# A perceiver block on one core: the first group's maxima in two pairs of PSUM banks, and a new order of the work ahead of the first scores

## The chip, the core and the metric

The kernel runs on one core of one Trainium2 chip. Its time is the device time of one execution in microseconds, and smaller is better. The engines are TensorE (PE in the profile, its weight loads PEld), VectorE (DVE), ScalarE (ACT), GpSimd (POOL) and SyncE (SP), which issues most DMAs. PSUM, where TensorE writes its results, has eight banks of 512 float32 columns.

## The reference

```
x = x + xattn(layernorm(x), ctx)      # 16 heads of 16; 4 x 256 queries, 4 x 4096 context rows of 192
x = x + window_attn(layernorm(x))     # half window 32
x = x + moe_ffn(layernorm(x))         # 16 banks, the best 2 of each token
# xattn:
score = einsum('bhqd,bhkd->bhqk', q, k) * scale
attn  = softmax(score, axis=-1)
out   = einsum('bhqk,bhkd->bhqd', attn, v) @ wo.T + bo
```

Only the cross attention, xattn, matters here. Its softmax needs the maximum of each query's 4096 scores.

## The kernel before

The cross attention is worked off in 16 groups: four batches, and in each four groups of four heads. Every group has two passes over its 4096 keys. The first pass computes scores with the queries on PSUM's partitions, and VectorE takes the maximum over each bank of 512 (`max_pair` on TensorE, `max_one` on VectorE). `max_end` makes the group's negated maximum from the 64 partial ones and splits it into three bfloat16 parts, and a small job `neg` writes these as rows next to the queries. The second pass computes the scores again with the keys on the partitions and the maximum already subtracted (`scores`); ScalarE takes the exponential, and TensorE weighs the values with it (`weigh`, two steps later).

A group has KT = 32 steps, all groups together STEPS = 512. The first pass runs LEAD = 36 steps ahead of the second: at step n TensorE issues `scores(n)`, the pair `max_pair(n + 36)`, the weighing of step n - 2, and then the side jobs of that step. Steps -36 to -1 hold no scores: here they are called the lead. Pair m is step m - 36's pair. All orders are written by hand: each engine's program runs the same loop over n and issues its own part of each job.

Side jobs are `k` (the projection of 1024 context rows to keys for four heads: 24 matmul records), `v` (256 rows to values for all heads), `turn1` (transposes of the normalized tokens of batches 1 to 3), `q` (their queries) and `neg`. Where the side jobs of the lead stand is the table `FIRST_AT`, from step to job; the first `FIRST_V` values' jobs stand ahead of the lead. Two pairs of banks, 0 and 1, 2 and 3, serve scores and side jobs in turn, so a job waits until ScalarE has emptied the job two places earlier (`bank_pair`). The maxima have banks 4, 5, 6 in a ring (`M_BANKS`): pair m writes banks (2m) % 3 and (2m + 1) % 3 of them and waits for 2m - 1 reductions, that is, until the first bank of pair m - 1 is reduced. Bank 7 (`O_BANK`) takes the weighed values.

Keys and queries are multiplied in single float32r passes: each is split into a high and a low part, and DMAs scatter the parts into 51 rows of `keys` and `queries`, of which some hold ones. The first keys come in two halves: the first is split by VectorE (`split_first`), the second by GpSimd (`split_next`), and each half is scattered by six DMAs of SyncE (`scatter_pair`; semaphores `ld_first`, `ld_k[0]`). Later keys are split by GpSimd (`split_keys`) and scattered by twelve DMAs (`scatter_k`). A `k` job's emptying on ScalarE waits until the pieces of the job before have landed, since both use `key_f`. The ones are written in advance by ScalarE, VectorE and GpSimd (`key_ones` and a memset).

Ahead of the lead TensorE runs some matmuls without use (`warm`), transposes the first batch's tokens (`first_rows`), makes their queries (`first_queries`), and then projects the first keys (`keys_of(0, 0)` and `keys_of(0, 1)`).

Of the kernel before, what the change touches and what calls it, by code (L numbers as in the profile page):

```python
# [7 lines left out]
F32 = mybir.dt.float32  # L8
# [8 lines left out]
P = 128  # L17
# [65 lines left out]
FIRST_V = 5  # L83
FIRST_AT = {-36: ("k", 1), -32: ("turn1", 0), -28: ("turn1", 1), -20: ("k", 2), -18: ("q", 0), -14: ("q", 1), -8: ("k", 3)}
FIRST_AT.update((n, ("v", 0, FIRST_V + j)) for j, n in enumerate((-34, -30, -26, -24, -22, -16, -12, -10, -6, -4, -2)))
# [4 lines left out]
M_BANKS = (4, 5, 6)  # L90
W_BANKS = (4, 5)
# [44 lines left out]
S_NO = {job: n for n, job in enumerate(S_JOBS)}  # L136

# [55 lines left out]
def build(nc, a, out, scratch):  # L193
    ctx = ExitStack()
    with ctx:
# [8 lines left out]
        def bank(i, n=1):  # L204
# [174 lines left out]
        dve_ozero, dve_rows1, pe_turn1, act_turn1, pe_q, act_q, pool_qh, pool_q, pool_bias = semaphores(  # L379
            "dve_ozero", "dve_rows1", "pe_turn1", "act_turn1", "pe_q", "act_q", "pool_qh", "pool_q",  # L380
            "pool_bias")
        pool_kones, dve_kones, act_kones, dve_warm, pool_vones, pool_qzero = semaphores(
            "pool_kones", "dve_kones", "act_kones", "dve_warm", "pool_vones", "pool_qzero")
# [49 lines left out]
        def load_q(e, g):  # L433
# [5 lines left out]
            for s in range(3):  # L439
# [10 lines left out]
        def _(e):  # L450
# [5 lines left out]
            def keys_of(f, part=None):  # L456
# [4 lines left out]
                if f == 2:  # L461
                    e.wait_ge(ld_wk, 48)
# [42 lines left out]
            def first_queries(m):  # L505
                if m == 0:
                    e.wait_ge(ld_wq, 32)
                    e.wait_ge(act_turn1, 1)
# [5 lines left out]
            def turn_rows(k):  # L514
                job = ("turn1", k)
                bank_pair(job)
                e.wait_ge(dve_rows1, TT)
# [14 lines left out]
            def max_pair(m):  # L532
# [13 lines left out]
                if m:  # L546
                    e.wait_ge(dve_max, 2 * m - 1)
                for i in range(2):
                    e.matmul(bank(M_BANKS[(2 * m + i) % 3]), queries[g % 3][64 * i:64 * i + STK, hh, qt * P:(qt + 1) * P],  # L549
# [241 lines left out]
            def early(j):  # L791
                dst = bank(M_BANKS[j % 2])
                if j == 0:
                    e.wait_ge(ld_b, 16 * 7)
                    e.wait_ge(dve_max, 2 * STEPS)
# [14 lines left out]
            warm(9)  # L810
            e.wait_ge(ld_const, 16)
            first_rows()
            warm(1)
            first_queries(0)
            e.wait_ge(ld_wk, 32)
            keys_of(0, 0)
            keys_of(0, 1)
# [232 lines left out]
        def _(e):  # L1050
            def first_rows():
                e.wait_ge(pe_turn1, 1)
                e.activation(xT1[:, :, 0:SEQ], bank(M_BANKS[0]).rearrange("p (k t) -> p k t", k=KE), ACT.Copy).then_inc(
                    act_turn1, 1)

# [86 lines left out]
            e.dma_start(wk[:, 1:], a["wkT"][:, 1:]).then_inc(ld_wk, 16)  # L1142
            e.wait_ge(ld_const, 16)
            e.activation(inverse[:, 0:P], identf, ACT.Exp)
            key_ones(0)
# [935 lines left out]
```

## Time and profile before

| | us |
|---|---|
| median of 3 runs | 1302.41 (1301.56 to 1303.14) |
| profiled execution | 1312.36 |
| its span | 1310.5 |
| start, to the first score pair | 28.82 |
| lead, to the scores of step 0 | 64.40 |
| steps 0 to 12, to the scores of step 13 | 24.36 |
| from there to the end | 1192.92 |
| TensorE busy, of the span | 1239.9 |
| VectorE busy | 872.2 |
| ScalarE busy | 710.5 |

The stretches are cut at starts of TensorE's instructions. The granted clock is the share of TensorE's full clock of 2.4 GHz that was granted; 0.50 is its lower level, 1.2 GHz.

### The profile page before, as it was taken

What the parts mean: (1) busy time and instruction counts of PE and PEld (TensorE: products, weight loads), DVE (VectorE), ACT (ScalarE), POOL (GpSimd) and SP (SyncE); (2) the same over time, 40 slices, a digit from 0 to 9 for tenths busy, and PEclk for the clock granted to TensorE, in tenths of its full rate; (3) what the DMA queues carried; (4) which work ended last, traced back from release to release, by engine and by line L of the source; (5) the groups of instructions that cost most, each with busy time, mean ns of one, the idle gap of its engine ahead of it and who ended that gap; (6) DMA issues with size and microseconds to landing.
All of it is one profiled execution on the core that took longest, in us unless ns stands there. A gap on an engine that the chain in (4) does not pass through costs nothing.

```text
span 1310.5 us, 29502 instructions
## 1 busy us (share of the span) xinstructions
PE 1239.9 (95%) x12126; PEld 705.9 (54%) x12126; DVE 872.2 (67%) x1701; ACT 710.5 (54%) x929; POOL 261.7 (20%) x255
## 2 busy tenths in 40 slices
PE   7779999999999999999999999999999988899994
PEld 4444444455544455544445554444556567677774
DVE  6777888776688877678886768893355775233233
ACT  4236777766677767667776667877433321121120
POOL 5141121111121221111211111202012232222220
PEclk8898999999999999999999999999999987999998
DMA  8473457333357344345563333511000006999983
GB/s 222 74 101 46 60 116 133 56 50 56 49 80 172 53 74 63 59 59 106 113 88 56 55 50 56 77 22 50 8 2 2 2 33 234 398 407 396 395 342 112
DMA packets 47685, 148.32 MB, mean 113 GB/s; under 512 B 16816, under 2 KB 20928, under 8 KB 39616
## 3 DMA queue, kind: packets, MB, share of 16 engines
q1 hardware_dynamic: 43664, 135.56, 44.0%
q0 software_dynamic: 2304, 6.29, 1.6%
q10 hardware_dynamic: 1584, 4.59, 0.9%
q8 instruction: 96, 1.57, 0.6%
q14 instruction: 37, 0.30, 0.1%
HBM read 87.68 MB, written 5.24 MB: 71 GB/s over the span
## 4 chain that ended last, share of the span: by engine, by line
PE 88%; ACT 3%; DVE 3%; issue 2%; DMA 2%; POOL 1%; SPq 0%; ACTq 0%; DVEq 0%; POOLq 0%
PE psum L589 21%; PE psum L571 15%; PE psum L549 11%; PE psum L470 7%; PE psum L487 7%; PE psum L1006 5%; PE psum L1034 4%; ACT wts L1084 2%; PE psum L1000 2%; PE psum L1031 2%; PE psum L661 2%; DVE part_max L1311 1%; PE psum L781 1%; PE psum L655 1%; PE psum L695 1%
## 5 line engine op out<-in xcount | busy, mean ns | idle before, releaser
L1311 DVE TENSOR_REDUCE part_max<-psum 128x1 f32<-128x512 f32 x1024 | 656.0, 685 | 181.1 <-PE psum L549 179.5
L1084 ACT ACTIVATE wts<-psum 128x1024 f32<-128x1024 f32 x512 | 516.1, 1023 | 97.8 <-PE psum L571 96.7
L589 PE MATMUL psum<-wts,vals 128*17 128x256 f32 x4096 | 319.3, 387 | 0.0
L571 PE MATMUL psum<-queries,keys 51*128 51x256 f32 x2048 | 261.0, 333 | 7.9 <-ACT wts L1084 7.0
L571 PEld LDWEIGHTS psum<-queries,keys 51*128 51x128 f32 x2048 | 158.3, 186 | 201.7 <-issue 143.2
L549 PE MATMUL psum<-keys,queries 51*128 51x512 f32 x1024 | 230.0, 445 | 25.0 <-DVE part_max L1311 14.9
L589 PEld LDWEIGHTS psum<-wts,vals 128*17 128x17 f32 x4096 | 69.7, 95 | 121.6 <-issue 98.4
L549 PEld LDWEIGHTS psum<-keys,queries 51*128 51x128 f32 x1024 | 97.9, 186 | 42.3 <-DVE part_max L1311 28.3
L1727 POOL CAST key_high<-key_low 128x1024 fp32r<-128x1024 f32 x31 | 32.1, 1037 | 407.0 <-ACT key_low L1091 402.7
L487 PE MATMUL psum<-wv,ctx_in 64*128 64x256 f32 x768 | 100.2, 396 | 0.0
L470 PE MATMUL psum<-ctx_in,wk 64*64 64x512 f32 x768 | 94.0, 614 | 0.0
L1250 ACT ACTIVATE hid<-psum,b1s 128x128 f32<-128x128 f32 (+1 forms) x124 | 31.7, 351 | 111.9 <-PE psum L1006 74.7
L487 PEld LDWEIGHTS psum<-wv,ctx_in 64*128 64x128 f32 x768 | 71.6, 190 | 27.9 <-issue 16.8
L1097 ACT ACTIVATE vals<-psum 128x512 f32<-128x512 f32 x64 | 38.3, 598 | 83.3 <-PE psum L487 83.3
L1091 ACT ACTIVATE key_low<-psum,bk 128x1024 f32<-128x1024 f32 x31 | 34.6, 1115 | 90.1 <-PE psum L470 90.1
L1729 POOL TENSOR_TENSOR key_low<-key_low,key_high 128x1024 fp32r<-128x1024 f32 x31 | 73.6, 2375 | 2.6
L1773 POOL TENSOR_TENSOR o_norm<-o_raw,inverse 128x256 f32<-128x256 f32 x15 | 11.0, 735 | 268.7 <-ACT inverse L1118 268.7
L1006 PE MATMUL psum<-xTt,w1s 128*128 128x128 f32 x544 | 63.6, 275 | 0.4 <-DVE xTt L1669 0.4
L1006 PEld LDWEIGHTS psum<-xTt,w1s 128*128 128x128 f32 x544 | 62.2, 192 | 0.6 <-issue 0.6
L1034 PE MATMUL psum<-w2s,hid 128*128 128x256 f32 x272 | 62.1, 382 | 0.0
L1689 DVE TENSOR_SCALAR hid<-psum,b1s 128x128 f32<-128x128 f32 (+1 forms) x124 | 30.5, 313 | 47.2 <-PE psum L1006 44.1
L1034 PEld LDWEIGHTS psum<-w2s,hid 128*128 128x128 f32 x272 | 50.4, 190 | 11.9 <-issue 5.7
(239 smaller groups left out, 969.7 us busy)
## 6 DMA issues: line engine op xcount, KB each, us to landing
keys<-key_high SPq DMA_DIRECT2D x256, 128.0 KB, 4.3
w1s<-in_W SPq DMA_DIRECT2D x31, 1024.0 KB, 9.4
w2s<-in_W SPq DMA_DIRECT2D x31, 1024.0 KB, 10.5
keys<-key_low SPq DMA_DIRECT2D x128, 128.0 KB, 6.1
ctx_in<-in_ctxT SPq DMA_DIRECT2D x12, 768.0 KB, 8.6
ctx_in<-in_ctxT ACTq DMA_DIRECT2D x4, 768.0 KB, 10.5
queries<-query_high SPq DMA_DIRECT2D x64, 32.0 KB, 4.5
queries<-query_low SPq DMA_DIRECT2D x32, 32.0 KB, 4.8
```

The lines of the kernel that those rows point to most:

```text
L470: t = e.matmul(bank(S_BANKS[S_NO["k", f] % 2] + odd)[64 * i:64 * i + 64], wk[rows, g % NG, r * 64:(r + 1) * 64], ctx_in[rows, c // 2 + i, ...
L487: m = e.matmul(bank(first + odd)[:, 0:EMB], ctx_in[rows, p, at:at + P], wv[rows, r], start=(r == 0), stop=(r == CB - 1))
L549: e.matmul(bank(M_BANKS[(2 * m + i) % 3]), queries[g % 3][64 * i:64 * i + STK, hh, qt * P:(qt + 1) * P], keys[64 * i:64 * i + STK, hh, slo ...
L571: m = e.matmul(bank(S_BANKS[S_NO["s", n] % 2] + i)[:, hh * SEQ:(hh + 1) * SEQ], keys[64 * i:64 * i + STK, hh, c, at:at + P], queries[g % 3 ...
L589: i = e.matmul(bank(O_BANK)[32 * j:32 * j + VW, 0:SEQ], vals[:, t, h * VW:(h + 1) * VW], wts[n % NW][:, j * SEQ:(j + 1) * SEQ], start=(t = ...
L1006: i = e.matmul(dst[:, q * P:(q + 1) * P], w1s[w[0]][:, k, hc * P:(hc + 1) * P], xTt[j % 2][:, k], start=(k == 0), stop=(k == KE - 1))
L1034: i = e.matmul(dst, hid[j % 2][:, hc], w2s[w[0]][:, hc], start=(hc == 0), stop=(hc == HC - 1))
L1084: i = e.activation(wts[n % NW], s_bank(job, 2), ACT.Exp, scale=QSCALE)
L1091: i = e.activation(key_f.rearrange("p c k -> p (c k)"), s_bank(job, 2), ACT.Identity, bias=bk[:, hg:hg + 1])
L1097: i = e.activation(vals[:, t:last + 1:CH // P].rearrange("p t (h w) -> p t h w", w=VW)[:, :, :, 0:HD], s_bank(job, 2).rearrange("p (t h w) ...
L1311: e.reduce_max(part_max[g % 2][:, hq, c:c + 1], bank(M_BANKS[n % 3]), AX_X).then_inc(dve_max, 1)
L1729: e.tensor_tensor(key_low, key_f, key_high.bitcast(F32), ALU.subtract).then_inc(pool_low, 1)
```

## The change

1. The maxima of the lead, pairs 0 to 35, use banks 4 and 5 and banks 6 and 7 in turn (`LEAD_BANKS`). One VectorE instruction, `max_both`, reduces both banks of a pair. Pair m waits until pair m - 2 is reduced. From pair 36 on banks and instructions are as before. The clearing of bank 7 moves to VectorE's step 0, behind the lead's last reduction. `maxed(n)` counts the reductions in the new way.
2. TensorE's order ahead of the lead is now: `warm`, the first half of the first keys, the transposes of the first tokens, the second half, both queries' matmuls, three values' jobs instead of five. VectorE instead of ScalarE copies the transposed tokens.
3. The lead's side jobs stand at other steps; four values' jobs stand at steps 1, 3, 5 and 7.
4. GpSimd instead of VectorE normalizes the tokens of batches 1 to 3.
5. ScalarE alone writes the ones that VectorE's memset and GpSimd's second one wrote; five pairs of these writes stand in the lead (`ONES_AT`), and `scatter_k` waits for those it needs.
6. `bq` is loaded ahead of `wq`. The first group's query loads are split: four are issued by ScalarE, two by SyncE behind the first keys' scatter. The second group's query loads and four small loads move from ahead of the lead to SyncE's step -32.

```diff
-FIRST_V = 5
-FIRST_AT = {-36: ("k", 1), -32: ("turn1", 0), -28: ("turn1", 1), -20: ("k", 2), ...
+FIRST_V = 3
+FIRST_AT = {-35: ("k", 1), -29: ("turn1", 0), -28: ("turn1", 1), -25: ("q", 0), ...
+ONES_AT = {-33: 14, -27: 16, -21: 0, -15: 2, -11: 4}
+LEAD_BANKS = (4, 6)
+def maxed(n):
+    return n // 2 + 1 if n < 2 * LEAD else n + 1 - LEAD
...
             def max_pair(m):
-                if m:
-                    e.wait_ge(dve_max, 2 * m - 1)
+                if m > LEAD:
+                    e.wait_ge(dve_max, maxed(2 * m - 2))
+                elif m > 1:
+                    e.wait_ge(dve_max, m - 1)
                 for i in range(2):
-                    e.matmul(bank(M_BANKS[(2 * m + i) % 3]), queries[g % 3]...
+                    e.matmul(bank(LEAD_BANKS[m % 2] + i if m < LEAD else M_BANKS[(2 * m + i) % 3]), queries[g % 3]...
...
             e.wait_ge(dve_warm, 1)
-            warm(9)
+            warm(10)
+            e.wait_ge(ld_wk, 32)
+            keys_of(0, 0)
             e.wait_ge(ld_const, 16)
             first_rows()
-            warm(1)
+            keys_of(0, 1)
             first_queries(0)
-            e.wait_ge(ld_wk, 32)
-            keys_of(0, 0)
-            keys_of(0, 1)
             first_queries(1)
...
             e.activation(inverse[:, 0:P], identf, ACT.Exp)
-            key_ones(0)
-            first_rows()
-            key_ones(2)
+            key_ones(slot(4))
+            e.wait_ge(ld_wk, 32)
+            first_keys(0)
             e.wait_ge(ld_wq, 32)
             first_queries(0)
-            key_ones(4)
-            e.wait_ge(ld_wk, 32)
-            first_keys(0)
             first_keys(1)
+            load_q(e, 0, (0, 2))
             first_queries(1)
             for j in range(FIRST_V):
                 empty(("v", 0, j))
+            key_ones(slot(6))
...
+                if n in ONES_AT:
+                    key_ones(ONES_AT[n])
...
+            def first_turned():
+                e.wait_ge(pe_turn1, 1)
+                e.tensor_copy(xT1[:, :, 0:SEQ], bank(M_BANKS[0]).rearrange("p (k t) -> p k t", k=KE)).then_inc(dve_turn1, 1)
+            def max_both(m):
+                g, u = divmod(m, KT)
+                c, j = divmod(u, GH)
+                e.wait_ge(pe_max, 2 * m + 2)
+                e.tensor_reduce(part_max[g % 2][:, j::GH, c], bank(LEAD_BANKS[m % 2], 2).rearrange("p (b c) -> p b c", b=2),
+                                AX_X, ALU.max).then_inc(dve_max, 1)
...
-            e.memset(bank(O_BANK), 0.0).then_inc(dve_ozero, 1)
-            for rows, landed in ((range(BT), ld_tok0), (range(BT, TT), ld_tok1)):
...
-                apply(xn1, rows, dve_rows1)
-                if rows[0] == 0:
-                    e.memset(keys[:, :, slot(4):slot(8)].bitcast(F32), 1.0).then_inc(dve_kones, 1)
-                    split_first()
+            apply(xn1, first, dve_rows1)
+            first_turned()
+            split_first()
+            e.wait_ge(ld_tok1, 16)
+            statistics(rest)
+            root(rest, dve_root1)
...
+                if n == 0:
+                    e.wait_ge(dve_max, LEAD)
+                    e.memset(bank(O_BANK)[:, 0:SEQ], 0.0).then_inc(dve_ozero, 1)
                 if m < STEPS:
-                    max_one(m, 0)
-                    max_one(m, 1)
+                    if m < LEAD:
+                        max_both(m)
+                    else:
+                        max_one(m, 0)
+                        max_one(m, 1)
...
-            key_ones(8, 2)
             split_next()
+            e.wait_ge(dve_root1, 1)
+            for i in range(BT, TT):
+                e.tensor_scalar(xn1[:, i], x[:, i], mv[:, i, 0:1], rstd[:, i:i + 1],
+                                ALU.subtract, ALU.mult).then_inc(pool_rows1, 1)
...
             def scatter_k(f):
+                if f < 5:
+                    e.wait_ge(act_kones, (4, 8, 12, 14)[f - 1])
...
+            e.dma_start(bq, a["bq"]).then_inc(ld_wq, 16)
             e.dma_start(wq, a["wqT"]).then_inc(ld_wq, 16)
-            e.dma_start(bq, a["bq"]).then_inc(ld_wq, 16)
...
-            load_q(e, 0)
             e.wait_ge(pool_kones, 1)
             for part in range(2):
                 e.wait_ge((dve_firsth, dve_firstl)[part], 1)
                 scatter_pair(0, 0, part, ld_first)
+            load_q(e, 0, (1,))
...
             for n in range(-LEAD, STEPS):
+                if n == 4 - LEAD:
+                    load_q(e, 1)
+                    for dst, src in ((lsel, "lsel"), (wo, "woT"), (bv, "bv"), (bo_bc, "bo")):
+                        e.dma_start(dst, a[src]).then_inc(ld_w, 16)
```

TensorE's start, first before, then after: `vals` are the matmuls without use, `ctx_in,wk` the keys' projection, `identf,xn_92` the transposes, `xT_93,wq` the queries, `wv,ctx_in` values, and `keys,queries_70` the score pairs of the first group.

```order
L494 MATMUL psum<-vals 128x256 x9
L501 MATMUL psum<-identf,xn_92 128x128 x4
L494 MATMUL psum<-vals 128x256
L510 MATMUL psum<-xT_93,wq 128x256 x2
L470 MATMUL psum<-ctx_in,wk 64x512 x12
L510 MATMUL psum<-xT_93,wq 128x256 x2
L487 MATMUL psum<-wv,ctx_in 128x256 x30
L549 MATMUL psum<-keys,queries_70 128x512 x2
L470 MATMUL psum<-ctx_in,wk 64x512 x12
```

```order
L503 MATMUL psum<-vals 128x256 x10
L479 MATMUL psum<-ctx_in,wk 64x512 x6
L510 MATMUL psum<-identf,xn_92 128x128 x4
L479 MATMUL psum<-ctx_in,wk 64x512 x6
L519 MATMUL psum<-xT_93,wq 128x256 x4
L496 MATMUL psum<-wv,ctx_in 128x256 x18
L560 MATMUL psum<-keys,queries_70 128x512 x4
L479 MATMUL psum<-ctx_in,wk 64x512 x12
```

The projection's first half stands ahead of the transposes, two values' jobs fewer stand ahead of the pairs, and two pairs instead of one stand ahead of the first k job.

VectorE around the first group's maxima, before and after (`part_max_84` and `part_max_85` are the partial maxima of the first and second group, `neg_max` and `neg_parts` the end of the group, `xn_92` the normalized tokens).

```order
L1294 TENSOR_SCALAR xn_92<-x,mv,rstd 128x256 x6
L1311 TENSOR_REDUCE part_max_84<-psum 128x1 x64
L1315 TENSOR_REDUCE neg_max<-part_max_84 128x8
L1319 CAST neg_parts<-neg_max 128x8
L1321 TENSOR_TENSOR neg_rest<-neg_max,neg_parts 128x8
L1323 CAST neg_parts<-neg_rest 128x8
L1325 TENSOR_TENSOR neg_parts<-neg_rest,neg_parts 128x8
L1311 TENSOR_REDUCE part_max_85<-psum 128x1 x64
```

```order
L1319 TENSOR_REDUCE part_max_84<-psum 128x2 x32
L1333 TENSOR_REDUCE neg_max<-part_max_84 128x8
L1337 CAST neg_parts<-neg_max 128x8
L1339 TENSOR_TENSOR neg_rest<-neg_max,neg_parts 128x8
L1341 CAST neg_parts<-neg_rest 128x8
L1343 TENSOR_TENSOR neg_parts<-neg_rest,neg_parts 128x8
L1319 TENSOR_REDUCE part_max_85<-psum 128x2 x4
L1480 MEMSET psum 128x256
L1329 TENSOR_REDUCE part_max_85<-psum 128x1 x56
```

36 instructions with two results each stand where 72 with one stood, the clearing of bank 7 stands behind them, and the six normalizations are gone from VectorE.

TensorE about step 0, before and after (`queries_70,keys` are scores of the first group, `keys,queries_71` pairs of the second, `wts_66` to `wts_69` weighings of steps 0 to 3).

```order
L571 MATMUL psum<-queries_70,keys 128x256 x4
L549 MATMUL psum<-keys,queries_71 128x512 x2
L589 MATMUL psum<-wts_66,vals 17x256 x4
L589 MATMUL psum<-wts_67,vals 17x256 x4
L571 MATMUL psum<-queries_70,keys 128x256 x4
L549 MATMUL psum<-keys,queries_71 128x512 x2
```

```order
L582 MATMUL psum<-queries_70,keys 128x256 x4
L560 MATMUL psum<-keys,queries_71 128x512 x2
L600 MATMUL psum<-wts_66,vals 17x256 x4
L600 MATMUL psum<-wts_67,vals 17x256 x4
L496 MATMUL psum<-wv,ctx_in 128x256 x6
L582 MATMUL psum<-queries_70,keys 128x256 x4
L560 MATMUL psum<-keys,queries_71 128x512 x2
```

These are steps 3 and 4: a values' job stands between them now, as it does behind steps 1, 5 and 7.

## Rows read from the trace of the kernel before

**Rows 1.** Busy time by stretches: length, then each engine's busy time, granted clock, DMA.

```profile
28.82:93.22 64.40, 50.69 (x312) 28.04 (x314) 46.57 (x78) 13.94 (x20) 20.64 (x17) 0.90 0.56 86
93.22:117.58 24.36, 22.37 (x192) 9.85 (x188) 17.98 (x28) 13.79 (x14) 0.00 (x0) 0.79 0.21 29
117.58:1310.50 1192.92, 1145.85 (x11512) 653.83 (x11508) 788.89 (x1545) 668.73 (x878) 223.25 (x218) 0.98 0.46 113
```

**Rows 2.** Chain of work that ended last, 0 to 35 us: start, duration, what.

```profile
13.43 3.42 PE psum L470 x18
...
18.08 1.39 DVE key_high L1300
...
22.69 6.09 DMA keys<-key_low
...
28.82 0.79 PE psum L549 x2
29.61 5.33 PE psum L470 x24
```

**Rows 3.** DMA issues from 1.60 to 1.68 us: count, size, us to landing.

```profile
ctx_in<-in_ctxT ACTq DMA_DIRECT2D x1, 768.0 KB, 7.6
```

**Rows 4.** Waits, 28.8 to 93.3 us: waiting, released by, us, times, longest.

```profile
DVE part_max L1311 <- PE psum L549: 17.3, 14, 4.6
```

**Rows 5.** Timeline of VectorE: start, duration, instructions merged with their count.

```profile
88.23 0.22 DVE L1315 TENSOR_REDUCE neg_max<-part_max 128x8 f32<-128x64 f32 x1
...
89.32 3.85 DVE L1311 TENSOR_REDUCE part_max<-psum 128x1 f32<-128x512 f32 x6
...
118.35 19.21 DVE L1311 TENSOR_REDUCE part_max<-psum 128x1 f32<-128x512 f32 x30 [2.70 <-PE psum L549]
```

**Rows 6.** Chain in the lead: a v, a k and a q job.

```profile
53.34 1.30 PE psum L487 x12
...
59.05 2.78 PE psum L470 x24
...
63.49 2.78 PE psum L528 x8
```

**Rows 7.** Busy time by stretches, the granted clock is third from the end.

```profile
28.80:35.00 6.20, 6.18 (x28) 1.72 (x28) 2.00 (x5) 0.00 (x0) 0.00 (x0) 0.50 0.78 124
...
42.00:45.30 3.30, 3.15 (x16) 1.99 (x12) 1.61 (x4) 0.53 (x1) 0.00 (x0) 0.51 1.02 129
...
52.30:93.20 40.90, 31.41 (x216) 18.09 (x218) 31.54 (x53) 9.39 (x14) 17.25 (x15) 1.00 0.46 66
...
96.70:106.90 10.20, 9.83 (x66) 4.23 (x66) 6.22 (x10) 4.54 (x5) 0.00 (x0) 0.50 0.13 19
```

**Rows 8.** Groups of instructions, shapes apart: shapes and count, busy us, mean ns.

```profile
L1311 DVE TENSOR_REDUCE part_max<-psum 128x1 f32<-128x512 f32 x1024 | 656.0, 685 | 181.1 <-PE psum L549 179.5
L1349 DVE TENSOR_REDUCE neg_max<-psum 128x4 f32<-128x640 f32 x32 | 26.4, 823 | 36.9 <-PE psum L661 36.9
...
L1856 POOL TENSOR_SCALAR xn<-x,mv,rstd 128x256 f32<-128x256 f32 x4 | 4.8, 1211 | 0.0
```

**Rows 9.** Chain behind the lead: starts of scores of steps 5, 6, 8, 9, and a later v.

```profile
103.06 0.73 PE psum L571 x4
...
105.20 0.73 PE psum L571 x4
...
108.42 0.43 PE psum L571 x4
...
109.70 0.43 PE psum L571 x4
...
529.71 1.50 PE psum L487 x12
```

**Rows 10.** Timeline: GpSimd's split of the second keys, SyncE's last issues of them.

```profile
36.19 1.04 POOL L1727 CAST key_high<-key_low 128x1024 fp32r<-128x1024 f32 x1 [10.56 <-ACT key_low L1091]
...
42.38 2.51 SPq L1902 DMA_DIRECT2D keys<-key_low  x4
```

## What I predicted

> **What bounds the kernel now.** I read the busy time by stretches first [rows 1]. From the scores of step 13 (117.58 us) to the end TensorE is busy for 1145.85 of 1192.92 us, and nothing that the change touches lies there. So whatever is won before 117.58 arrives at the end in full, and the question is how much shorter the first 117.58 us become. They have three parts: the start (0 to 28.82, the first score pair), the lead (64.40 us, 36 pairs with the side jobs between them) and steps 0 to 12 (24.36 us).
>
> The start is a chain of single events [rows 2]. The first half of the keys' projection runs from 13.43 to 16.85, VectorE casts it at 18.08, the pieces are scattered by DMA, the last of them is under way for 6.09 us, and 10.74 us after the cast the first pair runs at 28.82. The context tile that the projection reads had landed 7.6 us after its issue between 1.60 and 1.68, at 9.3 [rows 3]: the projection stood behind the queries' transposes and matmuls in TensorE's order, not behind its data.
>
> In the lead VectorE is busy for 46.57 of 64.40 us [rows 1] and waits 17.3 us for TensorE's pairs [rows 4]. Its work is 72 reductions of one bank; thirty in a row take 19.21 us, 0.640 each, 1.28 for a pair [rows 5]. The waits come from the side jobs: a values' job (v) takes TensorE 1.30 us, a keys' job (k) or a queries' job (q) 2.78 [rows 6]. With three banks in a ring TensorE writes the next pair only when the first bank of the last one is reduced, so what a job takes beyond about one reduction is lost on VectorE. The granted clock adds to it: 0.50, that is 1.2 GHz, from 28.8 to 35.0, where TensorE had waited for the keys, again from 42.0 to 45.3 and from 96.7 to 106.9, where it had run only pairs and scores at VectorE's pace; in 52.3 to 93.2 it is at 2.4 GHz [rows 7]; over the whole lead it averages 0.90 [rows 1]. The first k job took 5.33 us for that [rows 2].
>
> **The change part by part.** *Start.* The projection's first half can run at 9.3. With the 3.42 us of its row it ends at 12.7. Before the cast come now the four transposes and VectorE's copy of their 512 columns, priced like a reduction of as many, 0.69 [rows 8]; with as much for the transposes the cast is at 14.0 instead of 18.08, 4.1 us earlier. Behind the cast the order is the same six scatters, so I keep 10.74 us and put the first pair at 24.7. Bounds: all of the first half at 1.2 GHz costs 2.6 more, a first half at 2.4 GHz throughout 0.8 less: 1.5 to 4.9 us won. The four query loads moved to ScalarE's queue, bq ahead of wq, and the memsets of ones that leave VectorE and GpSimd and stand on ScalarE later cost nothing here: ScalarE has 13.94 us of work in the 64.40 us lead [rows 1], so the five pairs of writes of ones fit between its emptyings. If that cover were gone, each late emptying would hold TensorE's job two places later.
>
> *Reductions.* No row shows a reduction over 1024 elements in two banks. The nearest is one over 640 elements in two banks, 823 ns, against 685 for 512 in one [rows 8]: 1.08 ns an element, so 685 + 512 x 1.08 = 1.24 alone. In a row one overlap of 45 ns goes off (685 against 640), 1.19 a pair. The other ends are 1.15, both fixed parts saved, and 1.28, nothing saved. 36 x 1.19 = 42.8 us, where 36 x 1.28 = 46.1 stood.
>
> *Two pairs of banks.* TensorE may now write pair m as soon as pair m-2 is reduced. A job of J us behind pair m delays VectorE only if 0.33 (the pair) + J + 0.5 (the next pair, both banks) exceeds two reductions, 2.38; the 0.33 and 0.5 are estimates: the first pair, at 1.2 GHz, took 0.79 [rows 2], so at 2.4 GHz some 0.4 and the way to VectorE. A v at 1.30 gives 2.13: its wait is gone, nine times. A k or q at 2.78 leaves 1.25; for k2, k3, q0 and q1 5.0. The first k has two pairs ahead of it and costs 1.1 at 2.4 GHz. With 0.5 for the first pair, 0.5 for the two transposes in neighbouring steps, and 1.1 for the end of the group's maxima (88.23 to 89.32 [rows 5]) the sum is 42.8 + 1.1 + 5.0 + 1.1 + 0.5 + 0.5 = 51.0; step 0's scores stand some 0.6 ahead of the last reduction's end: 50.4. Before it TensorE waits for the keys again, so I take the first k at 1.2 GHz as in the row, 2.5 more: 52.9 against 64.40, 11.5 us won. Bounds: 14.0 plus 1.4 (reductions of 1.15) = 15.4, and 8.3 (1.28).
>
> The Trainium skill (Perfetto Trace Analysis, section Optimizing Scalar/DVE Operations) says that grouping helps a saturated engine, and that one which is not saturated but causes bubbles elsewhere is better served by smaller instructions. By that rule this stage, with VectorE at 46.57 of 64.40, is on the wrong side; the two pairs of banks are what brings it to the other, since VectorE would then work 43.9 of 52.9. The result by the rule is the third rival.
>
> *Steps 0 to 12.* Four v jobs move behind step 0. TensorE's step is 1.28 (108.42 to 109.70), a v there takes up to 1.50 (529.71) [rows 9]. 13 x 1.28 = 16.6, less two of 13 weighings that lie behind step 12, 1.1, plus four v at 1.40, 5.6, plus 2.7 for k4 and 0.3 for the memset that now stands on VectorE at step 0: 24.1 at 2.4 GHz. The row of before has 24.36, in which steps 3 to 7 ran at 2.14 a step (103.06 to 105.20 [rows 9]) at 1.2 GHz, 4.4 us lost. So the moved jobs cost what the clock gives back, if the v jobs at -1, 1 and 3 hold it up: 0.2 won; if they do not, 4.2 lost.
>
> *Sum.* 4.1 + 11.5 + 0.2 = 15.8. The profiled execution took 1312.36 with a span of 1310.5, some 10 us over the median of 1302.41; I carry the difference over as it is: 1296.6 for a profiled run, 1286.6 for the median.
>
> **The rivals.** *The clock falls again* (1292.7): at steps 3 to 7 as before, 4.4, and once more in the lead for some 3.4 us, 1.7. For it: stretches of three pairs alone behind q0 and q1 look like those ahead of the falls in [rows 7]. Against it: v jobs stand where the longest fall was. *The second keys come late* (1289.6). GpSimd now normalizes six tiles at 1.21 us, 7.3 [rows 8], ahead of k1's split. Before, that split began at 36.19 and its last scatter was issued at 44.89 [rows 10]; with 6.1 in flight the keys were there 14.8 later. I estimate the split at 33 and the landing at 48, and pair 16 asks for it at 47 to 50; 3 us are its price. *VectorE's merge brings nothing* (1291.1): at 1.28 a pair 3.2 us, and 0.22 at each of six waits because both banks must be there, 1.3. The two-bank row speaks against it. *The transfers, not the order, set the first pair* (1290.7): the keys land at 28.8 whatever stands ahead, 4.1. Against it, the scatters' data come from the chain of [rows 2]. *Slower* (1312): TensorE at 1.2 GHz through the whole lead, since with v hidden it runs 0.33 in 1.19 us in free steps. A v then leaves 0.66 + 2.6 + 1.0 - 2.38 = 1.9, nine times 17, and each of four k and q 3.5 more, 14; of these 31 the first stretch is counted already, 28 in all on 1284.1. It decides from about 60% of the lead at the lower level; before, the lead's mean of 0.90 [rows 1] is a fifth at 0.50.
>
> **How the numbers follow.** Forecast 0.48 (1286.6, by its own bounds 1282 to 1290), clock 0.20, late keys 0.10, no merge gain 0.10, transfers 0.08, slower 0.04. The best ends together (4.9, 15.4, 0.5) give 1281.6; the worst that I keep (1.5 at the start, the clock rival) about 1295.4. These are the range. Within 0.2%, 2.6 us, which is about what a measurement of this kernel can tell from no change, lies only a mixture of several rivals: faster 0.92, same 0.04, slower 0.04.
>
> **What would show it.** The first pair at 24 to 25.5 us and the cast at about 14; a two-bank reduction of 1.2 us; waits of VectorE in the lead near 7 instead of 17.3, none behind v; step 0's scores at about 77.6 instead of 93.22; step 13's at about 102; a granted clock near 1.0 from pair 4 on. Wrong would be: a pair 16 that waits for a DMA, a clock of 0.5 behind step 3, a pair that starts at 28, or a time after step 13 that differs from 1192.9 by more than 2 us.

## The result and the profile after

The changed kernel takes 1296.89 us in the median of 5 runs (1295.75 to 1298.34), the kernel before 1302.41 in the same comparison. The ratio is 0.9963, with a 95% interval of 0.9947 to 0.9979. It is faster by some 5 us. The time is 10.3 us above the forecast of 1286.6, and 1.5 us above the top of its range, about 1295.4.

The profiled execution of the changed kernel took 1298.09, 1.2 over its median. The third row of this table is a second profile of the unchanged kernel before, taken later (first experiment). It is set beside the others because it changes what there is to explain.

| us | first pair | lead | steps 0 to 12 | scores of step 13 | rest | span |
|---|---|---|---|---|---|---|
| before, as predicted from | 28.82 | 64.40 | 24.36 | 117.58 | 1192.92 | 1310.5 |
| forecast, from that profile | 24.7 | 52.9 | 24.1 | 101.7 | 1192.9 | 1294.6 |
| before, second profile | 27.45 | 64.35 | 20.45 | 112.25 | 1192.55 | 1304.8 |
| after | 27.51 | 53.96 | 24.27 | 105.74 | 1190.56 | 1296.3 |

Busy time by stretches, after; these answer to [rows 1]. Columns: stretch, length, then busy time of PE, PEld, DVE, ACT and POOL, granted clock, DMA share, GB/s.

```profile
0.00:27.51 27.51, 18.42 (x92) 11.63 (x93) 11.39 (x46) 10.11 (x13) 14.91 (x19) 1.00 0.85 257
27.51:81.47 53.96, 45.45 (x290) 24.64 (x290) 42.01 (x41) 22.17 (x27) 26.48 (x24) 0.91 0.66 102
81.47:105.74 24.27, 23.57 (x243) 13.09 (x240) 17.55 (x28) 15.36 (x18) 0.00 (x0) 1.00 0.14 19
105.74:1296.30 1190.56, 1144.18 (x11512) 653.04 (x11508) 789.14 (x1545) 668.77 (x878) 223.44 (x218) 0.98 0.47 114
```

The lead is 53.96 us long and VectorE is busy for 42.01 of it. Steps 0 to 12 hold TensorE for 23.57 of 24.27 us, at full clock: there is no wait left in them that a better order could take out, only jobs.

The start, chain of work that ended last, after ([rows 2]): start, duration, what.

```profile
1.68 7.32 DMA ctx_in<-in_ctxT
...
9.13 2.79 PE psum L479 x12
...
13.24 0.62 DVE key_high L1306
...
17.32 8.65 DMA keys<-key_low
25.98 1.54 issue
27.51 0.76 PE psum L560 x4
28.27 4.34 PE psum L479 x24
```

The projection starts at 9.13, and the cast of the keys at 13.24 is 0.8 ahead of the forecast. But the last piece of the first keys, issued at 17.32, is under way for 8.65 us, where [rows 2] have 6.09, and another 1.54 us pass before the first pair. The DMA issues of 20.6 to 21.1 us (columns: count, size, us to landing) show what fills these: the last of the four query loads on ScalarE's queue, begun at 20.4, took 7.0 and so landed at 27.4, 0.1 us ahead of the first pair. The first pair waits for the queries (`ld_q`) as well as for the keys.

```profile
queries<-query_high ACTq DMA_DIRECT2D x1, 32.0 KB, 7.0
```

The lead, groups with shapes apart, 27.51 to 81.47 us, after ([rows 4, 8]): shapes and count, busy us, mean ns, idle time before them and what ended it.

```profile
L1319 DVE TENSOR_REDUCE part_max<-psum 128x2 f32<-128x1024 f32 x36 | 41.9, 1219 | 15.3 <-PE psum L560 15.2
```

A two-bank reduction is 1.219 us long. In a row it takes less, on VectorE's timeline ([rows 5]):

```profile
33.11 9.35 DVE L1319 TENSOR_REDUCE part_max<-psum 128x2 f32<-128x1024 f32 x8 [2.70 <-PE psum L560]
...
70.74 5.75 DVE L1319 TENSOR_REDUCE part_max<-psum 128x2 f32<-128x1024 f32 x5 [1.43 <-PE psum L560]
```

That is 1.17 and 1.15 a pair, where 1.19 was forecast. VectorE waits 15.2 us for pairs; 4.0 of these belong to the first pair, so 11.2 remain, where about 7 were forecast. In the one profile whose clock never falls in the lead (six values ahead, below) VectorE waits 12.0 us, 4.9 of them for the first pair, and 7.1 remain. So the granted clock says why; it is the third number from the end ([rows 7]).

```profile
27.51:31.00 3.49, 3.49 (x20) 1.28 (x24) 2.36 (x2) 0.00 (x0) 3.49 (x4) 0.58 0.02 7
...
48.00:51.50 3.50, 2.87 (x16) 1.08 (x18) 2.90 (x3) 0.00 (x0) 0.00 (x0) 0.58 0.82 235
62.00:65.50 3.50, 3.50 (x20) 2.83 (x18) 2.55 (x3) 0.60 (x1) 3.50 (x4) 0.53 1.08 138
66.00:105.70 39.70, 36.45 (x346) 20.58 (x344) 31.38 (x44) 21.93 (x27) 7.54 (x9) 1.00 0.37 53
```

TensorE has its lower level, 1.2 GHz, three times in the lead: from the first pair on, at k2, and at two v jobs. From 66 us to step 13 it keeps 2.4 GHz. Behind step 0 a v job shows in TensorE's timeline as an extra 1.2 us between two scores (L582 scores, L496 the v job):

```profile
87.68 1.57 PE L496 MATMUL psum<-wv,ctx_in 64*128 64x256 f32 x12
88.89 0.59 PE L582 MATMUL psum<-queries,keys 51*128 51x256 f32 x4
...
90.20 0.50 PE L582 MATMUL psum<-queries,keys 51*128 51x256 f32 x4
```

### The profile page after: what moved, and what is told of

Same layout as the page of the kernel before. It is cut to its first block, busy times and chain, and to the rows that moved or that the text cites. A ratio compares the mean times of both kernels' runs of the same rounds, so it can differ in the third digit from the quotient of the medians.

```text
span 1296.3 us, 29473 instructions
## 1 busy us (share of the span) xinstructions
PE 1231.6 (95%) x12126; PEld 702.4 (54%) x12126; DVE 860.1 (66%) x1659; ACT 716.4 (55%) x936; POOL 264.8 (20%) x260
## 4 chain that ended last, share of the span: by engine, by line
PE 87%; DVE 4%; ACT 3%; issue 2%; DMA 2%; POOL 1%; SPq 0%; ACTq 0%; DVEq 0%; POOLq 0%
PE psum L600 21%; PE psum L582 15%; PE psum L560 10%; PE psum L479 7%; PE psum L496 6%; PE psum L1016 5%; PE psum L1044 4%; ACT wts L1089 2%; PE psum L1010 2%; PE psum L1041 2%; PE psum L672 2%; DVE part_max L1319 2%; PE psum L792 1%; PE psum L666 1%; PE psum L628 1%
## 5 line engine op out<-in xcount | busy, mean ns | idle before, releaser
L1329 DVE TENSOR_REDUCE part_max<-psum 128x1 f32<-128x512 f32 x952 | 609.7, 685 | 163.9 <-PE psum L560 162.5
L582 PE MATMUL psum<-queries,keys 51*128 51x256 f32 x2048 | 260.6, 333 | 8.4 <-ACT wts L1089 7.0
L582 PEld LDWEIGHTS psum<-queries,keys 51*128 51x128 f32 x2048 | 157.6, 185 | 200.0 <-issue 141.6
L560 PE MATMUL psum<-keys,queries 51*128 51x512 f32 x1024 | 225.8, 439 | 18.6 <-DVE part_max L1319 8.4
L496 PE MATMUL psum<-wv,ctx_in 64*128 64x256 f32 x768 | 99.9, 393 | 2.2 <-ACT vals L1102 2.1
L496 PEld LDWEIGHTS psum<-wv,ctx_in 64*128 64x128 f32 x768 | 70.5, 188 | 31.5 <-issue 17.6
L479 PEld LDWEIGHTS psum<-ctx_in,wk 64*64 64x64 f32 x768 | 27.7, 136 | 54.0 <-issue 52.5
## 6 DMA issues: line engine op xcount, KB each, us to landing
ctx_in<-in_ctxT ACTq DMA_DIRECT2D x4, 768.0 KB, 10.7
```

Of the source, the lines that this page charges most:

```text
L479: t = e.matmul(bank(S_BANKS[S_NO["k", f] % 2] + odd)[64 * i:64 * i + 64], wk[rows, g % NG, r * 64:(r + 1) * 64], ctx_in[rows, c // 2 + i, ...
L496: m = e.matmul(bank(first + odd)[:, 0:EMB], ctx_in[rows, p, at:at + P], wv[rows, r], start=(r == 0), stop=(r == CB - 1))
L560: e.matmul(bank(LEAD_BANKS[m % 2] + i if m < LEAD else M_BANKS[(2 * m + i) % 3]), queries[g % 3][64 * i:64 * i + STK, hh, qt * P:(qt + 1) ...
L582: m = e.matmul(bank(S_BANKS[S_NO["s", n] % 2] + i)[:, hh * SEQ:(hh + 1) * SEQ], keys[64 * i:64 * i + STK, hh, c, at:at + P], queries[g % 3 ...
L1329: e.reduce_max(part_max[g % 2][:, hq, c:c + 1], bank(M_BANKS[n % 3]), AX_X).then_inc(dve_max, 1)
```

## The experiments

Each ratio is against runs of the kernel before on the same chip in the same session.

| run | median us | ratio | 95% interval |
|---|---|---|---|
| the change | 1296.89 | 0.9963 | 0.9947 to 0.9979 |
| before again | 1303.75 | 0.9992 | 0.9975 to 1.0008 |
| pairs only | 1296.35 | 0.9936 | 0.9914 to 0.9959 |
| order only | 1311.43 | 1.0055 | 1.0035 to 1.0076 |
| single reductions | 1296.97 | 0.9946 | 0.9926 to 0.9965 |
| values late, pairs only | 1299.98 | 0.9972 | 0.9956 to 0.9988 |
| old table | 1295.91 | 0.9930 | 0.9913 to 0.9947 |
| six values ahead | 1289.79 | 0.9906 | 0.9882 to 0.9930 |
| six values, queries first | 1289.34 | 0.9897 | 0.9873 to 0.9920 |
| queries first | 1294.51 | 0.9927 | 0.9905 to 0.9948 |
| filled wait | 1298.65 | 0.9963 | 0.9947 to 0.9980 |
| late loads | 1303.08 | 0.9993 | 0.9980 to 1.0007 |
| combined | 1304.19 | 1.0004 | 0.9988 to 1.0020 |

### Was the profile of before like the other executions?

No edit.

> The kernel before, unchanged, with a new profile. Theory A: the one profiled execution on which the prediction rests (1312.36) was some 10 us longer than the others because TensorE had the lower clock in stretches that most executions do not have; then this profile ends near 1302, the scores of step 13 stand at 107 to 109 us instead of 117.58, and the stretch from there to the end is again 1192.9 within 1. Rival B: the first 117.58 us are the same in every execution and the 10 us lie behind step 13; then step 13 stands at 117.6 again and the rest takes about 1183. Time against the kernel before: ratio 1.000 by both.

Busy time by stretches of this second profile:

```profile
27.45:91.80 64.35, 50.62 (x313) 28.35 (x314) 46.71 (x78) 13.95 (x20) 20.66 (x17) 0.90 0.58 88
91.80:112.25 20.45, 18.27 (x193) 8.49 (x190) 17.91 (x28) 13.78 (x14) 0.00 (x0) 1.00 0.25 35
112.25:1304.80 1192.55, 1145.86 (x11512) 653.80 (x11508) 789.51 (x1545) 668.76 (x878) 223.50 (x218) 0.98 0.46 113
```

Theory A holds in part. The lead (64.35) and the rest (1192.55) repeat within 0.4 us, but steps 0 to 12 take 20.45 us at a granted clock of 1.00, where [rows 1] have 24.36 at 0.79. So the long fall behind step 3 is not in every execution of this kernel. Nor is it peculiar to the first profile: three runs below have the same jobs at steps 0 to 12, and their profiles show such a fall too (pairs only 23.06 us, old table 23.52, combined 23.01). Step 13 stands at 112.25, outside the 107 to 109 expected: this execution (1306.62) is itself 2.9 over its median of 1303.75, and the times of the unchanged kernel spread over some 10 us. This spread goes with the clock: in 67 other executions of it the mean granted clock lies between 0.973 and 0.983, 0.978 in the median. The four at 0.973 and 0.974 took 1307.2 to 1309.7 us, those at 0.982 and 0.983 took 1298.4 to 1302.2. The profile that the prediction used has 0.972 and 1312.36, this second one 0.977.

### The pairs of banks alone, and the order alone

Pairs only, on the kernel before (the reductions and the clearing of bank 7 move with it):

```diff
-                if m:
-                    e.wait_ge(dve_max, 2 * m - 1)
+                if m > LEAD:
+                    e.wait_ge(dve_max, maxed(2 * m - 2))
+                elif m > 1:
+                    e.wait_ge(dve_max, m - 1)
```

> The kernel before with the two pairs of banks and the two-bank reductions alone (clearing of bank 7 moved to step 0 as it must be); start, order of jobs and loads as before. Theory A (the first pair, the k and q jobs and 36 reductions are what a usual execution pays in the lead): 36 x (1.28 - 1.16) = 4.3 from the merge and some 0.6 at each of four k and q jobs, 2.4, so 6 to 7 us: 1295.5 to 1296.5, that is, the pairs are all of the gain. Rival B (the order gives a third or more): 1299 or above.

1296.35: theory A. The banks and the reductions bring all that the whole change brings. Stretches of the lead and of steps 0 to 12:

```profile
27.44:80.47 53.03, 44.94 (x313) 26.79 (x314) 43.71 (x43) 13.84 (x20) 20.69 (x17) 0.97 0.68 105
80.47:103.53 23.06, 20.84 (x194) 9.38 (x190) 18.26 (x29) 13.66 (x14) 0.00 (x0) 0.85 0.27 36
```

The lead is 11.3 shorter than in the second profile of before, with all eleven v jobs in it. Some of that is the clock (0.97 against 0.90); the medians of that session differ by 7.3. In steps 0 to 12 this execution had the clock's fall (0.85).

Order only is the changed kernel with the ring back:

```diff
-                    if m < LEAD:
-                        max_both(m)
-                    else:
-                        max_one(m, 0)
-                        max_one(m, 1)
+                    max_one(m, 0)
+                    max_one(m, 1)
```

> The changed kernel with the maxima in the old ring of three banks and one reduction per bank; the new start, order and loads stay. Theory A: the start gives 1.3, the four v jobs out of the lead give about 1, the same four behind step 0 cost 5.6, and a usual execution of before has no low clock at steps 3 to 7 that could be won back: 1305 to 1306, slower than before. Rival B (the low clock of steps 3 to 7 is in every execution of before, and the moved v jobs take it away, 4.4): 1301 to 1302.

1311.43, slower than before by 0.55%, and by more than either theory said. Its stretches:

```profile
25.16:94.98 69.82, 54.12 (x289) 28.07 (x290) 46.81 (x77) 22.16 (x27) 26.68 (x24) 0.81 0.56 84
94.98:119.24 24.26, 23.71 (x243) 13.05 (x240) 17.34 (x28) 15.36 (x18) 0.00 (x0) 1.00 0.01 2
```

Steps 0 to 12 cost 24.26 as theory A had it. The lead became longer, 69.82 at a clock of 0.81, with fewer jobs in it than before. That the low clock is the cause was not tried by itself.

### The merge of two reductions into one

```diff
-                e.wait_ge(pe_max, 2 * m + 2)
-                e.tensor_reduce(part_max[g % 2][:, j::GH, c], bank(LEAD_BANKS[m % 2], 2)...
+                for i in range(2):
+                    e.wait_ge(pe_max, 2 * m + 1 + i)
+                    r = e.reduce_max(part_max[g % 2][:, j + GH * i, c:c + 1], bank(LEAD_BANKS[m % 2] + i), AX_X)
+                r.then_inc(dve_max, 1)
```

> The changed kernel with two one-bank reductions for each pair of the lead; the two pairs of banks, the order and the loads stay. Theory A: VectorE sets the pace of most of the lead, so each pair costs the 0.12 us again that the merge saved (1.28 against 1.16 in a row): 36 x 0.12 = 4.3, 1301. Rival B: TensorE's side jobs set it (the lead holds about 44 us of TensorE work at 2.4 GHz, against 42 of reductions), and only the rows of pairs without a job count: 1 to 2 us, 1298 to 1299.

1296.97: less than either theory, no difference from the change. Its lead, and the group of its reductions there:

```profile
26.87:78.27 51.40, 42.23 (x289) 23.64 (x290) 43.98 (x76) 22.59 (x28) 26.55 (x24) 0.97 0.70 108
```

```profile
L1320 DVE TENSOR_REDUCE part_max<-psum 128x1 f32<-128x512 f32 x71 | 43.4, 681 | 10.5 <-PE psum L560 10.3
```

VectorE works a little longer (43.98 against 42.01 us) and waits less (10.3 against 15.2). The clock differs between the two executions too (0.97 against 0.91), so the waits are not the merge's doing alone; but in the medians its 3.2 us do not show. The two pairs of banks are the gain, not the single instruction. (Two pairs without the merge were tried with the new order only.)

### What a values' job costs behind step 0

On the pairs alone, the last four v jobs of the lead go behind step 0:

```diff
-... enumerate((-34, -30, -26, -24, -22, -16, -12, -10, -6, -4, -2)))
+... enumerate((-34, -30, -26, -24, -22, -16, -12, 1, 3, 5, 7)))
```

> The kernel before with the two pairs of banks alone (1296.35), and the last four values' jobs of the lead moved to steps 1, 3, 5 and 7. Theory A (in the lead a values' job is hidden behind the reductions, behind step 0 it costs 0.95): 3.8 more, 1300. Rival B (in the lead it costs as much, since TensorE's jobs set the pace there too, or the moved jobs keep the clock up at steps 1 to 5): 1296 to 1297.5.

1299.98 against 1296.35, 3.6 us more (the intervals of the two ratios just overlap): theory A. This execution took 27.04 us for steps 0 to 12 at a clock of 0.88. Its fall lies between 77.5 and 88.0 us (0.51 there), so it begins ahead of the moved jobs. The last v job before them stands at step -12 here and at -1 in the change, so this does not try whether the change's jobs hold the clock up. In all six profiles with the change's jobs about step 0 (the change, order only, single reductions, queries first, late loads, filled wait) steps 0 to 12 have 1.00 and take 24.25 to 24.42 us.

```profile
81.32:108.36 27.04, 25.77 (x240) 14.73 (x236) 18.41 (x29) 14.99 (x17) 0.00 (x0) 0.88 0.23 31
```

The old table of jobs on the changed kernel:

```diff
-FIRST_V = 3
+FIRST_V = 5
-FIRST_AT = {-35: ("k", 1), -29: ("turn1", 0), ...
+FIRST_AT = {-36: ("k", 1), -32: ("turn1", 0), ...
```

> The changed kernel with the side jobs at the places of the kernel before (five values' jobs ahead of the lead, eleven in it, none behind step 0). Theory A: four values' jobs behind step 0 cost 3.8 (24.27 for steps 0 to 12 against 20.45 in the second profile of the kernel before, where the clock did not fall) and almost nothing where they stood (the pairs alone with the old order have a lead of 53.03, the change 53.96): 1293. Rival B: without them the clock falls at steps 1 to 5 as in the profile of the pairs alone (23.06 for steps 0 to 12): 1296 to 1297, no gain.

1295.91, between the two and not told apart from the change. Steps 0 to 12 did have the fall:

```profile
82.54:106.06 23.52, 21.43 (x192) 9.65 (x188) 18.02 (x28) 13.62 (x14) 0.00 (x0) 0.82 0.23 30
```

And a new wait came into the lead; the chain:

```profile
39.76 7.32 DMA keys<-key_low
47.08 0.04 issue
47.13 0.80 PE psum L560 x2
47.92 5.33 PE psum L479 x24
```

Pair 16 waited 3.00 us for the second keys, whose last piece took 7.32 to land, and the k job behind that wait ran at the lower clock, 5.33 instead of 2.81. In the change k1 stands one step later and its keys were in time.

Six v jobs ahead of the lead, in the gap in which TensorE waits for the keys and queries, and one of the four behind step 0:

```diff
-FIRST_V = 3
+FIRST_V = 6
-... enumerate((-32, -30, -27, -14, -12, -7, -5, -3, -1, 1, 3, 5, 7)))
+... enumerate((-32, -30, -27, -14, -12, -7, -5, -3, -1, 1)))
```

> The changed kernel with six values' jobs ahead of the lead instead of three; of the four behind step 0 one stays, at step 1. TensorE has nothing to do from about 23.7 to 27.5 us there. Theory A (a values' job behind step 0 costs about 0.95, one in that gap nothing): steps 0 to 12 take 21.4 instead of 24.27, 2.9 won: 1294.0; if TensorE's clock stays up at the first k job too, 1.7 more. Rival B (without the jobs the clock falls at steps 3 to 7, and three jobs more hold the first pair up): 1296 to 1297.

1289.79, ratio 0.9906 (0.9882 to 0.9930): better than both kernels, and more than theory A with its clock bonus. All stretches:

```profile
0.00:28.78 28.78, 23.69 (x128) 16.06 (x129) 11.60 (x46) 10.49 (x15) 15.74 (x20) 1.00 0.83 247
28.78:78.51 49.73, 40.87 (x288) 22.65 (x290) 41.81 (x41) 23.58 (x29) 25.51 (x23) 1.00 0.71 109
78.51:98.99 20.48, 19.78 (x206) 9.71 (x202) 17.53 (x28) 14.08 (x15) 0.00 (x0) 1.00 0.18 24
98.99:1286.70 1187.71, 1140.16 (x11512) 650.30 (x11508) 789.38 (x1545) 668.82 (x878) 223.35 (x218) 0.99 0.46 114
```

The first pair is 1.3 later than after the change, but steps 0 to 12 are back at 20.48: the v job left at step 1 costs nothing there, so the other three had cost the 3.8. And the lead is 49.73 at a clock of 1.00 throughout. TensorE is busy for 23.69 us ahead of the first pair instead of 18.42.

### The clock at the first keys' job

Twenty matmuls without use between the last v job and the first pair:

```diff
+            e.wait_ge(act_q, KE)
+            for _ in range(20):
+                e.matmul(bank(LEAD_BANKS[1])[:, 0:SEQ], wq[:, 0, 0:P], xT1[:, 0, 0:SEQ], start=True, stop=True)
```

> The changed kernel with 20 matmuls of 256 columns without use on TensorE between the last values' job and the first pair, where it has nothing to do. Theory A (the fall of the clock from 28 to 31 us follows from that idle time and costs the first k job 1.7): the first k takes 2.8 instead of 4.4 and 1295.2. Rival B (the next fall only comes earlier or later, or the matmuls hold the first pair up): 1297 to 1298.

TensorE's timeline and the lead's stretch:

```profile
22.00 10.51 PE L833 MATMUL psum<-xT,wq 128*128 128x256 f32 x40
32.44 0.73 PE L560 MATMUL psum<-keys,queries 51*128 51x512 f32 x4
```

```profile
32.44:83.86 51.42, 42.58 (x289) 23.09 (x290) 41.81 (x41) 22.15 (x27) 20.74 (x17) 0.97 0.69 105
```

The filling was too long (10.51 us) and held the first pair up by 4.9, so the time is no better: 1298.65, as rival B had it. But the first k job then takes 2.81 us (it was 4.41), and the lead is 2.5 shorter. The fall is not gone, it came earlier, inside the filling:

```profile
22.00:25.50 3.50, 3.50 (x11) 2.84 (x10) 0.17 (x1) 2.48 (x3) 3.12 (x3) 0.53 1.06 159
```

The single reductions have the change's start without the filling; there too the fall lies at 21.9 to 25.3 us and the first k takes 2.81. So this run does not show that the filling keeps the clock up. Over all profiles the idle time and the fall go together with one exception: in the eight in which TensorE had waited 3.0 to 5.5 us just ahead of the first pair, the first k took 4.0 to 5.4 us in seven and 2.81 in pairs only; in the other six, with 0 to 2.1 us of waiting, it took 2.81.

### What sets the first pair

Queries first:

```diff
-            keys_of(0, 1)
             first_queries(0)
+            keys_of(0, 1)
...
-            first_keys(1)
             load_q(e, 0, (0, 2))
+            first_keys(1)
```

> The changed kernel with the queries' first projection ahead of the second half of the keys, and ScalarE's four query loads ahead of its emptying of that half. Theory: the first pair (27.51) waited for the last of these loads, issued at 20.4 with 7.0 us to its landing; now they are issued about 2 us earlier and the keys' pieces (landed at 25.98) come last: first pair at 26.0 to 26.3, 1.2 to 1.5 us won, 1295.5. Rival: the 1.5 us behind the keys' landing belong to something else, the first pair stays at 27.5 and the time at 1296.9.

The first pair came at 28.81, neither at 26 nor at 27.5: now the last piece of the keys took 9.9 us, to 27.29, and the last of SyncE's query loads, begun at 18.9, took 9.8, to 28.7.

```profile
keys<-key_low SPq DMA_DIRECT2D x1, 128.0 KB, 9.9
...
queries<-query_low SPq DMA_DIRECT2D x1, 32.0 KB, 9.8
```

So the theory had the right transfers and the wrong one of them last. The first pair starts 0.1 us behind the landing of the last query load in this profile, in that of the change, and in four more: order only (load begun at 18.46, 6.6 us; first pair 25.16), single reductions (20.17, 6.6; 26.87), six values (20.53, 8.2; 28.78) and late loads (below). With the old start it follows the keys instead, 0.04 us behind their last piece (28.78 and 28.82 in [rows 2]).

The median is 2.4 below the change's, with intervals that just overlap; the first pair of its profile doesn't explain it. The same edit on the kernel with six v jobs:

> The same with the queries' first projection ahead of the second half of the keys, and ScalarE's four query loads ahead of its emptying of that half. Theory A: the queries' loads no longer come last, first pair about 1 earlier: 1293.0. Rival B: the pieces of the keys and the loads share the same transfers and the first pair varies between 24.5 and 29 whatever the order: as the run before, 1294, within 1.

1289.34 against 1289.79: rival B in time, no difference.

Two loads moved out of the start:

```diff
-            e.dma_start(wk[:, 1:], a["wkT"][:, 1:]).then_inc(ld_wk_rest, 16)
...
-            e.dma_start(x[:, BT:], a["x"][:, BT:]).then_inc(ld_tok1, 16)
...
             load_q(e, 0, (1,))
+            e.dma_start(x[:, BT:], a["x"][:, BT:]).then_inc(ld_tok1, 16)
...
                 if n == 4 - LEAD:
+                    e.dma_start(wk[:, 1:], a["wkT"][:, 1:]).then_inc(ld_wk_rest, 16)
```

> The changed kernel with two loads moved out of the start: the tokens of batches 1 to 3 (768 KB) behind the first keys' scatter and the queries' two loads on SyncE, and the rest of wk (288 KB) to SyncE's step -32. Theory: the first keys' pieces (8.7 us from issue to landing for the last) and the queries' (7.0) are late because these loads still run until 24; with them away the landings come back to the 4 to 5 us of the earlier pieces: first pair at 23.5 to 25 instead of 27.51, 1293 to 1294. Rival: the pieces hold each other up, first pair at 26.5 or later, 1296.

```profile
keys<-key_low SPq DMA_DIRECT2D x1, 128.0 KB, 4.6
...
queries<-query_high ACTq DMA_DIRECT2D x1, 32.0 KB, 6.9
```

```profile
PE psum L479 <- DMA wk<-in_wkT: 6.1, 1, 6.1
```

The last piece of the first keys landed after 4.6 us instead of 8.65. That the two loads had held it up is not shown by this: with both in place it took 4.9 with the old table, 4.7 with six values and queries first. The tokens' load now runs beside the query loads, of which the last took 6.9, to 26.7, and the first pair came at 26.82, within the rival's bound. And SyncE reaches step -32 only behind the scatter of k1, so k2 waited 6.1 us for wk: 1303.08. All three edits together, with the old table:

> The old places of the side jobs, the late loads and the queries' first projection ahead of the second half of the keys, all on the changed kernel. Theory (the terms add): 1296.9 less 3.8 for the values' jobs, less 3 to 4 for the start: 1289 to 1290. Rival (TensorE's clock takes back what the orders give): 1293 to 1296.

1304.19, past both theories: the tokens came late (VectorE waited 10.5 us for them), then the transposes, the second keys (2.8) and wk (0.6).

## Why the prediction missed, step by step

**The sum: the step that failed.** "I carry the difference over as it is" left the 10 us between the profiled execution and the median outside the sum, as if the change could not touch them. Profile against profile the forecast was 1296.6, and 1298.09 was measured; but this profile lies 1.2 over its median and not 10. So 8.8 of the 10.3 us missed are this step, and 1.5 the terms. The execution that the prediction used had a lower clock (0.972) than any of 67 others (0.973 to 0.983), and with the clock goes the time. In the second profile 3.9 of them are gone in steps 0 to 12 and 1.4 in the start, both stretches that the sum counts from; 0.4 more are gone in the rest, and where the 4.2 between that profile and the median of 1302.41 lie no trace tells. With the second profile as the base the forecast's own new lengths would give 24.7 + 52.9 + 24.1 = 101.7 against 112.25: 10.5 won, not 15.8. The profiles show 6.5 won to step 13, the medians 5.5 in all. That the terms were only 1.5 off against the first profile is in part luck: to step 13 it gives 11.8 won instead of 15.8, and 2.4 came from the rest, where nothing was forecast.

**Steps 0 to 12.** The new length was put at 24.1, and 24.27 was measured; "if the v jobs at -1, 1 and 3 hold it up" came true, at a clock of 1.00. What failed is what it was compared with: "The row of before has 24.36, in which steps 3 to 7 ran at 2.14 a step (...) at 1.2 GHz, 4.4 us lost. So the moved jobs cost what the clock gives back (...): 0.2 won". A fall that some executions have and others have not was booked as always there. Of five profiles with the old jobs at these steps four have it (23.01 to 24.36); the second one of the kernel before has 20.45, and against it the moved v jobs cost 3.8. How many of the executions behind the median have it no trace shows. The run with only those four jobs moved is 3.6 slower; the one that takes three of them away again has 20.48.

**The start** (4.1 forecast). The cast came even earlier than said, at 13.24; "I keep 10.74 us" from the cast to the first pair failed, 14.3 passed. Of the 3.5 more, 2.0 are the keys, whose last piece landed 12.7 us behind the cast instead of 10.7, and 1.5 are the query loads moved to ScalarE's queue. The prediction had these "cost nothing here", with a look at ScalarE's work and none at their landing. The rival "the transfers, not the order, set the first pair" is nearer to what happened, though it was the queries that came last and not the keys. In four profiles with the new start as the change has it and three or five v jobs ahead of the lead the first pair stood at 27.51, 25.16, 26.87 and 24.55, mean 26.0, against 28.82, 27.45, 27.44 and 26.82, mean 27.6, with the old start: some 1.6 won. Six v jobs had it at 28.78.

**The lead** (52.9 forecast, 53.96 measured): its total held, not its inside. Waits behind k and q jobs and the low clock took 11.2 us where about 7 were forecast, while the reductions took 1.15 to 1.17 in a row and not 1.19. The merge, 3.2 of the sum, gave nothing that the runs show; what the prediction named a rival, "VectorE's merge brings nothing", was nearer. The forecast's lead at 2.4 GHz throughout was 50.4; the run whose clock never fell has 49.73, with 7.1 us of waits. So the two pairs of banks worked as said. The v waits went but for 0.3 and 0.95 us, the latter at the lower clock, and no DMA held pair 16.

The Trainium skill (Perfetto Trace Analysis, section Optimizing Scalar/DVE Operations) has grouping help a saturated engine, and smaller instructions an engine that is not saturated but causes bubbles. In this lead VectorE is busy for 42.01 of 53.96 us, and grouping and not grouping gave the same time, 1296.89 and 1296.97: the first half of the rule agrees with the runs, and the second half's gain does not show.

**The clock** "near 1.0 from pair 4 on" missed: there were falls at k2 and at two v jobs. It did stay at 1.00 behind step 3. **The rest** was to stay within 2 us of 1192.9; it was 1190.56, 2.3 less. Over all profiles it lies between 1187.71 and 1192.92. The shortest has a granted clock of 0.99 there and the others 0.98; more was not tried.

**Open**: what sets the landing of the last query load, and so the first pair; why the clock falls in one execution and not in another; and why the order alone lengthens the lead.

## What to carry to other kernels

Before a stall of one profile is counted as a gain, profile the unchanged kernel again: a term that rests on TensorE's low clock, or on the time of one landing, has to be seen in more than one execution, above all when the profiled time is off the median. The mean granted clock of the other executions shows whether the profiled one is like them. A second pair of buffers between producer and consumer was worth all of the gain, and a shorter consumer instruction nothing once the producer's jobs set the pace. Side jobs belong into a gap where TensorE waits anyway, since there they cost nothing here, and in both profiles with six of them there the clock did not fall at the first k; behind the start of a TensorE-bound stretch each cost about one us. And a load that is moved to another queue has to be followed to its landing, even where the engine that issues it has time.

## What was not expected of the hardware

The same program had a granted clock of 0.79 over steps 0 to 12 in one execution and 1.00 in another, 3.9 us apart, and over 67 executions its time followed the mean granted clock, from 1298.4 us at 0.983 to 1309.7 at 0.974. And one and the same transfer, the last 128 KB piece of the first keys, took 4.6 to 9.9 us to land with the new start; no run shows why.
